# Audio tower on one core: two feed-forward row groups interleaved, other PSUM banks, 99 tiles, reordered loads

### Which function is being tuned?

```python
def reference(x, ...):                       # x: 128 sequences
    h = _L0_tok_ref(x, W, b, gamma, beta)    # 46 patches of 512 values per sequence -> 256, layer norm
    h = h + _L0_attn_ref(_layernorm(h), ...)
    h = h + _L0_ffn_ref(_layernorm(h), ...)
    return h

def _L0_attn_ref(x, ...):                    # 2 layers, 8 heads of 32
    for i in range(L):
        xn = layer_norm(x, ln1_scale[i], ln1_bias[i])
        heads = retention(xn, wq[i], wk[i], wv[i], gammas)
        y = group_norm(heads, gn_scale[i], gn_bias[i], H)
        tmp = xn @ Wg[i]
        x = (tmp * sigmoid(tmp)) * y @ Wo[i] + x
        xn2 = layer_norm(x, ln2_scale[i], ln2_bias[i])
        x = gelu(xn2 @ ffn_w1[i]) @ ffn_w2[i] + x        # 256 -> 1024 -> 256
    return x

def _L0_ffn_ref(x, ...):                     # 8 experts, each token goes to 2
    logits = clip(xf @ router_w.T); probs = softmax(logits); top 2 of 8
    for eid in range(8):
        gate, up = split((xf * dense_gate[:, eid]) @ gate_up_w[eid].T)
        out = out + (silu(gate) * up) @ down_w[eid].T    # 256 -> 2 x 512 -> 256
```

### Which lines change?

Five edits. (1) `ffn2` for the first two row groups runs together: seven of the eight high-by-high products of group 0, the same seven of group 1, and then, group by group, what is left. (2) `wo` moves from banks 7, 4, 2 to 1, 3, 2, and `xfT` from 1, 3 to 4, 7. (3) 99 tiles in place of 100, with an odd end in every engine's loop. (4) The way in: ScalarE issues the first two attention weight pieces at once and splits them; the other pieces come later; TensorE starts on the first load and the patches, and waits for the constants only ahead of its first transposes; the centring of the value weights and the preparation of constants are ordered ahead of the embedding on VectorE; the low parts of pieces 2 to 5 move from GpSimd to VectorE in iterations 0 and 1, and that of piece 1 from VectorE to GpSimd. (5) The first three experts' weights are loaded in iteration ITEMS + 1 (33), behind the load of `hb`; their splits move behind the eviction of `xn2T` and in between the low parts of `hid`.

```diff
-TILES += TILES % 2
-BANKS = {... "wo": (7, 4, 2), "xfT": (1, 3),
+BANKS = {... "wo": (1, 3, 2), "xfT": (4, 7),
...
 sync, iteration:
                     load(sp, h_d, it.block("finish"), hb, h_back.sem)
+                if it.n == ITEMS + 1:
+                    left(w, ("wo", 2), back=1)
+                    apart()
+                    left(w, ("yT", 1), back=1)
+                    apart()
+                    w.at(gated, DC, back=1)
+                    apart()
+                    for e in range(3):
+                        load_expert(e)
...
-                if it.n == ITEMS:
-                    left(w, ("wo", 2))
-                    apart()
-                    left(w, ("yT", 1))
-                    apart()
-                    w.at(gated, DC)
-                    apart()
-                    for e in range(3):
-                        load_expert(e)
...
 tensor:
-            pe.wait_ge(cleared, CLEARED)
-            pe.wait_ge(first_in, 16 * 2)
+            pe.wait_ge(cleared, 8)
+            pe.wait_ge(first_in, 16)
-                if it.n == -1:
-                    pe.wait_ge(consts_in, 16 * 8)
...
-                def ffn2(j):
+                def ffn2_pass(out, j, f, k):
+                    x, z = [(0, 0), (1, 0), (0, 1)][k]
                     m = ROWS[j]
-                    bk, done = start(("ffn2", j))
-                    product_of_halves(bk[0:m, 0:D], [...], None if j else "hid", swapped=True).then_inc(done, 1)
+                    return pe.matmul(out[0:m, 0:D], hid[:, z, f, j * P:j * P + m], w_f2[:, x, f], start=k == f == 0, stop=k == 2 and f == FC - 1)
+                def ffn2(js):
+                    banks = [start(("ffn2", j)) for j in js]
+                    for (out, _), j in zip(banks, js):
+                        for f in range(FC - 1):
+                            if j == 0:
+                                w.at(hi_ready["hid"], f + 1)
+                            ffn2_pass(out, j, f, 0)
+                    for (out, done), j in zip(banks, js):
+                        if j == 0:
+                            w.at(hi_ready["hid"], FC)
+                        ffn2_pass(out, j, FC - 1, 0)
+                        for k in (1, 2):
+                            for f in range(FC):
+                                if j == 0 and k == 2:
+                                    w.at(lo_ready["hid"], f + 1)
+                                last = ffn2_pass(out, j, f, k)
+                        last.then_inc(done, 1)
...
-                    for j in range(2):
-                        ffn2(j)
+                    ffn2((0, 1))
+                if it.n == -1:
+                    pe.wait_ge(cleared, CLEARED)
+                    pe.wait_ge(consts_in, 16 * 8)
...
 scalar:
-            act.wait_ge(first_in, 16 * 2)
-            act.wait_ge(patches_in.sem, 16)
-            for q in range(6):
-                ...
+            for q in range(2):
+                load_early_part(q)
+            for q in range(2):
+                early_hi_part(q)
+            act.wait_ge(first_in, 16 * 2)
+            act.wait_ge(patches_in.sem, 16)
+            for q in range(2, 6):
+                load_early_part(q)
+            act.dma_start(w_o[:], w_att_d[:, :, 4]).then_inc(w_o_in, 16)
...
-                if it.n == ITEMS + 1:
-                    split_experts(1, 3)                      # ahead of the yT and xn2T evictions
...
                     leave_normed("feed", "xn2T", xn2T, 2, ...)
+                if it.n == ITEMS + 1:
+                    split_experts(0, 1)
...
+                if it.n == ITEMS + 1:
+                    split_experts(1, 3)                      # ahead of gelu(2)
...
 vector:
-                if it.n == -1:
-                    prepare()
+                if it.n == 0:
+                    w.at(lo_ready["xnT"], DC, back=1)
+                    for q in range(2, 4):
+                        early_lo_part(q)
                 sine_product(0)
+                if it.n == 1:
+                    for q in range(4, 6):
+                        early_lo_part(q)
...
                 if it.n == ITEMS + 1:
-                    split_experts(1, 3)
+                    split_experts(0, 1)
                     first_table()
...
+                if it.n == -1:
+                    dve.wait_ge(early_in[1], 16)
+                    centre_v(early_piece(1)[2], 0)
+                    prepare()
                 if it.has("embed"):
                     ...
                     measure("embed", hb, "embed1", stats["embed1"])
-                    if it.n == -1:
-                        dve.wait_ge(early_in[1], 16)
-                        centre_v(early_piece(1)[2], 0)
...
                 hid_lo(1)
+                if it.n == ITEMS + 1:
+                    split_experts(1, 2)
...
                 hid_lo(3)
+                if it.n == ITEMS + 1:
+                    split_experts(2, 3)
...
 gpsimd:
+                if it.n == -1:
+                    early_lo_part(0)
+                    early_lo_part(1)
                 if it.has("embed"):
                     root("embed", "embed1", 0, stats["embed1"], roots["embed1"])
-                if it.n == -1:
-                    early_lo_part(0)
...
-                if it.n in (-1, 0):
-                    for q in range(2 * it.n + 4, 2 * it.n + 6):
-                        early_lo_part(q)
...
             with pool.Fori(4, TILES // 2) as i:
                 even(i)
                 odd(i)
+            even(TILES // 2)
```

More of the change, by code:

```diff
@@ L174, in group_order @@
     yield "route", ("prefix", 0)
-BANKS = {"q": (1, 3), "k": (0, 2), "embed": (4, 5, 6), "yT": (1, 3), "xn2T": (0, 2), "v": (4, 7), "g": (5, 6), "wo": (7, 4, 2), "xfT": (1, 3),
+BANKS = {"q": (1, 3), "k": (0, 2), "embed": (4, 5, 6), "yT": (1, 3), "xn2T": (0, 2), "v": (4, 7), "g": (5, 6), "wo": (1, 3, 2), "xfT": (4, 7),
          "logits": (0,), "scores": (4, 5, 6, 7), "y": (0, 2), "ffn1": (0, 2, 1, 3, 4, 5, 6, 7), "ffn2": (1, 3, 6), "xnT": (4, 5), "prefix": (7,)}
@@ L620, in _ @@
                 load_two(i)
-            for u in range(2):
-                sp.wait_ge(e_added[u].sem, 16 * (TILES // 2))
+            sp.wait_ge(e_x_ready[0].sem, TILES // 2)
+            load_tile(TILES - 1, 0)
+            sp.wait_ge(e_added[0].sem, 16 * (TILES // 2 + 1))
+            sp.wait_ge(e_added[1].sem, 16 * (TILES // 2))
         @block.tensor
         def _(pe):
-            pe.wait_ge(cleared, CLEARED)
-            pe.wait_ge(first_in, 16 * 2)
+            pe.wait_ge(cleared, 8)
+            pe.wait_ge(first_in, 16)
             def iteration(it):
@@ L702, in ffn1 @@
                                                        for c in range(DC)], None if f else "xn2T").then_inc(done, 1)
-                def ffn2(j):
+                def ffn2_pass(out, j, f, k):
+                    x, z = [(0, 0), (1, 0), (0, 1)][k]
                     m = ROWS[j]
-                    bk, done = start(("ffn2", j))
-                    product_of_halves(bk[0:m, 0:D], [([w_f2[:, k, f] for k in range(2)], [hid[:, k, f, j * P:j * P + m] for k in range(2)])
-                                                     for f in range(FC)], None if j else "hid", swapped=True).then_inc(done, 1)
+                    return pe.matmul(out[0:m, 0:D], hid[:, z, f, j * P:j * P + m], w_f2[:, x, f], start=k == f == 0, stop=k == 2 and f == FC - 1)
[16 more added lines that the diff above has]
+                        last.then_inc(done, 1)
                 if it.has("attend"):
@@ L805, in iteration @@
                 if it.has("feed"):
-                    ffn2(2)
+                    ffn2((2,))
                 if it.has("route") and it.n < LAST:
@@ L904, in _ @@
             pe.wait_ge(tab_ready, 2)
-            with pe.Fori(SAFE // 2 - 2, TILES // 2 - 3) as i:
+            with pe.Fori(SAFE // 2 - 2, TILES // 2 - 2) as i:
                 even(i)
                 odd(i)
-            r = TILES // 2 - 1
-            gate_up(TILES - 2, 0, r)
+            r = TILES // 2
+            gate_up(TILES - 1, 0, r)
             turn_hidden(1, r - 1)
-            turn_in(1, r)
-            down(TILES - 4, 0, r - 1, r - 1)
-            gate_up(TILES - 1, 1, r)
+            down(TILES - 3, 0, r - 1, r - 1)
             turn_hidden(0, r)
[L915 to L918, removed]
+            down(TILES - 2, 1, r - 1, r)
+            down(TILES - 1, 0, r, r)
         @block.scalar
         def _(act):
-            act.wait_ge(first_in, 16 * 2)
-            act.wait_ge(patches_in.sem, 16)
-            for q in range(6):
[L927 to L930, removed]
             def early_hi_part(q):
@@ L938, in early_hi_part, with load_early_part @@
                 act.activation(hi, src, ACT.Copy).then_inc(early_hi, 1)
+            def load_early_part(q):
+                _, src, dst = early_piece(q)
+                act.dma_start(dst, src).then_inc(early_in[q], 16)
+            for q in range(2):
[7 more added lines that the diff above has]
```

(30 more changed lines are left out.)

### What did one profiled run look like?

One profiled execution on the slowest core, in us unless ns is written; L12 is line 12 of the kernel. 1 busy time (PEld: TensorE's weight loads), 2 busy tenths in 40 slices (PEclk: granted clock), 3 DMA queues, 4 the chain that ended last, 5 costly groups with the idle time before them and its releaser, 6 DMA issues.

```text
span 1922.3 us, 50028 instructions
## 1 busy us (share of the span) xinstructions
PE 1786.9 (93%) x18280; PEld 1633.0 (85%) x18281; DVE 1181.4 (61%) x3318; ACT 886.5 (46%) x1853; POOL 947.6 (49%) x1001
## 2 busy tenths in 40 slices
PE   4799999999999998999999999987699999999996
PEld 3689989999999998999999888987588888888885
DVE  5865666656766556677677666766664455445442
ACT  2354545554555554666665655655422222222221
POOL 3534444344543454477776777763553333333332
PEclk8799999999999999999999999997799999999998
DMA  5112111112120111121221212214633333333332
GB/s 195 65 41 72 64 56 50 49 64 72 57 71 33 50 69 63 41 69 61 81 69 65 70 57 81 73 50 151 214 81 56 53 53 50 50 53 52 50 51 33
DMA packets 85571, 131.58 MB, mean 68 GB/s; under 512 B 10640, under 2 KB 67472, under 8 KB 84368
## 3 DMA queue, kind: packets, MB, share of 16 engines
q1 hardware_dynamic: 64736, 98.71, 15.6%
q0 software_dynamic: 19392, 26.69, 8.0%
q10 hardware_dynamic: 1264, 3.67, 0.5%
HBM read 58.93 MB, written 45.98 MB: 55 GB/s over the span
## 4 chain that ended last, share of the span: by engine, by line
PE 64%; ACT 12%; DVE 11%; issue 5%; DMA 4%; POOL 2%; SPq 1%; POOLq 0%; DVEq 0%; ACTq 0%
PE ps L670 26%; PE ps L842 14%; PE ps L862 9%; PE ps L655 7%; DVE hb L1341 2%; PE ps L788 2%; ACT hid_whole L949 2%; PE ps L849 2%; ACT hid L954 2%; PE ps L769 2%; ACT xn L988 2%; DVE stat_embed L1149 2%; PE ps L678 1%; PE ps L828 1%; DVE hb L1337 1%
## 5 line engine op out<-in xcount | busy, mean ns | idle before, releaser
L842 PE MATMUL ps<-w_e,e_inT 128*128 x1200 | 318.5, 415 | 9.8 <-DVE w_e L1469 6.6
L670 PE MATMUL ps<-xn2T,w_f 128*128 128x368 f32 x1536 | 308.1, 351 | 12.9 <-ACT xn2T_whole L949 4.7
L670 PE MATMUL ps<-w_f,hid 128*128 128x256 f32 (+1 forms) x2304 | 294.2, 283 | 11.3 <-ACT hid L954 11.2
L670 PEld LDWEIGHTS ps<-w_f,hid 128*128 128x128 f32 (+1 forms) x2304 | 279.7, 184 | 18.8 <-ACT hid L954 18.6
L670 PEld LDWEIGHTS ps<-xn2T,w_f 128*128 128x128 f32 x1536 | 268.2, 196 | 26.7 <-DVE x_mid L1202 7.3
L842 PEld LDWEIGHTS ps<-w_e,e_inT 128*128 128x128 f32 x1200 | 228.2, 190 | 61.4 <-issue 10.3
L670 PE MATMUL ps<-xnT,w_att 128*128 128x368 f32 x1152 | 222.6, 348 | 7.4 <-DVE w_f L1184 4.4
L1189 DVE TENSOR_TENSOR hid<-hid_whole,hid 128x368 fp32r<-128x368 f32 x256 | 140.7, 550 | 140.0 <-ACT hid_whole L949 139.9
L670 PEld LDWEIGHTS ps<-xnT,w_att 128*128 128x128 f32 x1152 | 206.2, 196 | 10.6 <-DVE w_f L1184 4.6
L1553 DVE SCALAR_TENSOR_TENSOR e_hid<-ps,e_gate,e_act 128x512 f32<-128x512 f32 x100 | 75.1, 751 | 225.7 <-PE ps L842 225.4
L1742 POOL DMA_INDIRECT out<-e_out,index x100 | 157.3, 1573 | 113.4 <-ACT e_out L1076 71.9
(11 more groups left out here) (200 smaller groups left out, 3184.5 us busy)
## 6 DMA issues: line engine op xcount, KB each, us to landing
swapped_qk<-qk SPq DMA_DIRECT2D x128, 184.0 KB, 2.2
e_in<-expert_rows SPq DMA_DIRECT2D x100, 132.5 KB, 2.1
patches<-in_x SPq DMA_DIRECT2D x16, 736.0 KB, 4.2
w_e<-in_w_gu SPq DMA_DIRECT2D x8, 1024.0 KB, 7.3
embedded<-hb SPq DMA_DIRECT2D x16, 256.0 KB, 2.2
between_layers<-x_mid SPq DMA_DIRECT2D x16, 256.0 KB, 2.2
x_in<-between_layers SPq DMA_DIRECT2D x16, 256.0 KB, 2.7
hb<-embedded SPq DMA_DIRECT2D x16, 256.0 KB
```

Of the source, the lines that this page charges most:

```text
L670: last = pe.matmul(out, a, b, start=k == c == 0, stop=k == 2 and c == n - 1)
L842: last = pe.matmul(ps[:, 1 + 2 * n + u, :], e_inT[u][:, x, c], w_e[:, bass.ds(e, 1), at:at + EFF].rearrange("p a n -> p (a n)"), start=k = ...
```

### What were the times without the change?

| what | value |
|---|---|
| time, median of 3 runs | 1924.2 us (1921.7 to 1926.67) |
| profiled execution, its own time | 1924.16 us |
| its span in the trace | 1922.3 us |
| PE busy | 1786.9 us (93%) |
| DVE, ACT, POOL busy | 1181.4, 886.5, 947.6 us |
| PE busy in 0 to 40 us, granted clock | 13.23 us, 0.79 |
| PE busy in 120 to 640 us, granted clock | 510.50 us, 1.00 |
| PE busy in 1330 to 1350 us, granted clock | 15.74 us, 0.58 |
| reduction of the value columns (L1165), start | 20.10 us |
| the three instructions of L1337, from 49.62 us, in iteration 0 | 1.30 us |
| weight low part on DVE in iteration -1 (L1356) | 1.19 us from 27.77 us |
| chain of waits, `hb<-embedded` from 1313.82 us | 13.80 us |

### Did it help?

| | before | after |
|---|---|---|
| time, median | 1925.43 us (1921.7 to 1927.49, 4 runs) | 1879.01 us (1874.59 to 1880.79, 4 runs) |
| profiled execution: span | 1922.3 us | 1876.5 us |
| PE busy | 1786.9 us (93%) | 1770.3 us (94%) |
| mean granted clock | 0.965 | 0.967 |

A forecast was written before the change was run, and what follows sets the result against it. TensorE, 93% busy, was taken to bound both phases. Savings of 8 (feed-forward), 2 (banks), 9 (start), 5 (passage) and 5 us (end) sum to 29, taken as 27 for overlap: 1897 us, range 1884 to 1909.

The forecast's parts named there:

- three thin stretches: Start, passage between the phases, and end of the kernel, where TensorE starves; forecast savings 9, 5 and 5 us.
- the second feed-forward product with its first two row groups interleaved: Both layers: seven products of group 1 fill TensorE's 11.2 us of waits for the last high part of `hid`; 8 us saved.
- `wo`, the output projection, in other banks: Layers: removes 7.6 us of waits for v's eviction from bank 7, but the gates come at nearly the same moment; 2 us saved.
- Way in: Kernel start: earlier first product 2 us, centring off the embedding's chain 3.5, tiny 128x3 operation 2, iteration 0 about 1.5; together 9.
- Passage: Between layers and experts: `xn2T` eviction no longer queued behind expert weights, `hb` sooner, router's chain about 4 us earlier; 5 us saved.
- End: Kernel end: the last additions to the output are serial, 4.94 us apart, and one goes; 5 us saved.
- The way to a slower kernel: Attention weights delay patches and constants, experts' splits hold up ScalarE and TensorE in iteration 33; about 1931 us, slower chance 0.02.

### Why was the prediction wrong?

**Direction and bound: right.** The forecast said that TensorE bounds the kernel in both phases, that only its stops and three thin stretches count, and that the kernel would be faster by 27 us. It became faster by 46 (ratio 0.9763), and the 96 expert tiles in the middle, where TensorE was busy in 500.0 of 502.4 us, took 494.2 and 494.1 us.

**The step that failed: the two edits of the layers as two separate terms, 8 us for the second feed-forward product with its first two row groups interleaved, 2 us for `wo`, the output projection, in other banks.** Measured by a marker of every item, the two layers together became 22.0 us shorter, 4.3 in layer 1 and 17.7 in layer 2. The main cause of the measured outcome is that each edit lets the other one work, an interaction. With both edits undone in the changed kernel it took 1904.9 us; with only the new banks 1900.1; with only the interleaved product 1898.4; with both 1879.0. Each alone gives 5 or 6.5 us, hardly more than the noise and not far from the 2 and 8 of the forecast; both give 26, so some 14 us come only from having both. The forecast read each gain off its own row of waits and then cut the sum "since such savings overlap". They do the contrary here.

**Why they need each other.** The interleaved product ends row group 0 later, and VectorE, which works in order, makes its last addition to `x_mid`, the item's running sum, 2.0 us later against TensorE. `hb`, the reloaded rows to which that sum is added, its statistics, `xf`, its normalised rows, and, behind `xf` on ScalarE, the eviction of v from PSUM follow, v 1.0 us later. With `wo` in bank 7, which v must leave first, `wo` starts at 12.4 in place of 11.4 us after the start of the item, and the 0.6 us won behind it are lost ahead of it: in the changed kernel with the old banks layer 2 takes 628.6 us, with the interleaved product or without. TensorE's wait for v grew from a median of 0.47 to 1.49 us. With `wo` in a bank free of v it starts at 10.8 us, when the gates of GpSimd are ready, and both gains stay, 1.37 us per item by the medians of items 19 to 30, 1.1 us by the whole layer. That it is the eviction was shown by moving ScalarE's eviction of v ahead of `xf`, with the old banks: 1880.4 us in place of 1898.4, and `wo` at 10.8 us again. The banks alone bring little: `wo` waits for the gates until 11.0 us, only 0.4 us less than it did for v (11.4 us), and the feed-forward product then stands for the last high part of `hid` again: from `wo` to the next item 28.1 us in place of 27.8.

**Also mis-sized: the stop itself.** TensorE stopped once per item for the last high part of `hid`; the row of waits said 11.2 us for 33 stops, 0.34 each, and the forecast took 8 us of the 11.2. From start to start a stop cost 0.62 us (48 products in 6.29 us before, 5.67 after), because a product's record is 0.28 us long while the products start 0.117 us apart, so the idle row begins late. For `wo` the same: 12 products of the gates and the wait behind them took 2.71 us before and 2.08 after, 0.63 us, in rows of 0.45 to 0.47.

**Way in: forecast 9, measured 10.4 us.** The first product started 1.0 us earlier, not 2, since the patches, beside the first attention weights, landed at 8.7 us where they had landed at 6.1. The chain of the embedding made it up: the three instructions of VectorE that had taken 3.25 us took 1.30, and the 128x3 one 0.16 in place of 2.29. The forecast gave the time from 20.10 to 24.97 us to the centring of the value weights; the centring had 1.6 us of it, and 2.0 went to one of the three instructions, 2.45 us long in place of 0.5 beside a subtraction of GpSimd for the weights (2.40 us from 21.49 us) that the change also moved. TensorE's wait for the first normalised rows fell from 16.6 to 10.4 us. In the stretch between the markers of items 0 and 1 (60.8 to 95.7 us before) 3.6 us were gained, where the forecast gave 1.5 to iteration 0; TensorE's busy time for the same 367 products fell by 2.3 us of it, at a granted clock of 0.83 in place of 0.74. The forecast had no term for the clock, and why it was higher was not isolated.

**Passage: forecast 5, measured 7.4 us.** The forecast named two reasons, the splits ahead of the eviction of `xn2T` and the late `hb`, and gave `hb` no price of its own. The load of `hb` is the main one: with the three experts' loads put back ahead of the load of `hb`, and the splits left in their new place, the kernel took 1886.5 us, 7.5 more, and TensorE waited 7.63 us for the low part of `xn2T` where it waits 2.88. Some 3 us behind item 31 depend on the feed-forward product and the banks as well: with both undone that part took 634.4 in place of 631.1 us.

**End: forecast 5, measured 5.9 us.** One addition to the output less; the last ones start 4.8 to 5.5 us apart in both kernels.

**The way to a slower kernel** (patches delayed, splits holding up iteration 33) did not make it slower. The patches and the last constants did land 2.6 and 2.7 us later, but TensorE no longer waits for the constants there, and its first wait fell from 9.9 to 8.9 us; the passage became shorter.

**What stays open.** Why the last addition to `x_mid` moves by 2.0 us when row group 0 is done only about 0.75 us later is read from the traces and was not isolated by a run. The traces add up: by the medians of items 19 to 30 the addition of row group 1 starts 0.67 us later, and two small operations between it and the last addition take 1.72 us together in place of 0.37. In the changed kernel they lie beside GpSimd's subtraction for `xnT` (0.89 and 0.83 us in item 22); in the kernel before they came ahead of it and took 0.18 and 0.19.

### What carries over to other kernels?

Two waits of the same engine in one cycle are not two terms. Before adding them up, or discounting them, follow what ends each of them back to the instruction that both depend on, and ask what the first edit does to the moment at which the second wait ends: an edit can be worth 5 us alone and 20 us with the other. On an engine whose instructions overlap, read the cost of a stop from start to start and not from the idle column. A bank or a buffer ties its next user to the whole in-order queue of the engine that empties it; another bank and another place in that queue were equally good here within the noise (1879.0 and 1880.4 us, 0.9763 and 0.9783 of the kernel before).

### What did the runs show of the hardware that was not expected?

Some small operations of VectorE that stand beside a large one of GpSimd last until the large one ends. The rows of the changed kernel in the gap between two additions of item 22, timeline:

```profile
875.91 1.77 POOL L1682 TENSOR_TENSOR xnT<-xnT_whole,xnT 128x368 fp32r<-128x368 f32 x2 [1.19 <-ACT xnT_whole L972]
875.98 0.89 DVE L1242 TENSOR_TENSOR gtmp<-groot 128x32 f32<-128x32 f32 x1
876.90 0.83 DVE L1244 SCALAR_TENSOR_TENSOR gtmp<-gtmp,gvar 128x32 f32<-128x32 f32 x1
...
877.77 0.19 DVE L1246 SCALAR_TENSOR_TENSOR groot<-gtmp,groot 128x32 f32<-128x32 f32 x1
```

Two subtractions of GpSimd take 1.77 us, and the two operations on 128x32 elements that start in that time take 0.89 and 0.83 us; the next one, behind it, takes 0.19. The Trainium skill, "SBUF — State Buffer", section SBUF: two separate sides, says that VectorE instructions with two SBUF inputs and GpSimd instructions that read SBUF take turns on one pair of ports, each holding it for its whole length. These rows agree. Not every operation is held up: with one of its inputs in PSUM an addition of 128x256 took the 0.42 us that it takes elsewhere, at 13.12 us of the changed kernel, inside a subtraction of GpSimd from 12.84 to 15.30 us. On the way in of the kernel before, the 128x3 operation with its 2.29 us from 30.73 us stood beside a subtraction of GpSimd of 2.34 us from 30.66 us.
